# Thirteen tiles of rows: fetched one row at a time by SyncE, or gathered by GpSimd

**Trace summary.** How to read it: one execution, slowest core, us unless ns; L and a number is a source line. 1 busy time by engine, 2 the same in 40 slices (tenths; PEclk the granted TensorE clock), 3 DMA queues, 4 the chain that set the end, 5 groups by cost and what they waited for, 6 DMA issues and landing times.

```text
span 1991.2 us, 29247 instructions
## 1 busy us (share of the span) xinstructions
PE 1364.6 (69%) x6657; PEld 1039.4 (52%) x6657; DVE 1233.9 (62%) x4648; ACT 593.6 (30%) x1489; POOL 1484.5 (75%) x1579
## 2 busy tenths in 40 slices
PE   1756676767676766676767676766777776667676
PEld 1645655555455555454545555555555555555554
DVE  7788375656565656565656565656656565656565
ACT  2323423232323232323232232323232323232322
POOL 7777677777777777777777777777777777777774
PEclk9987779888888888888888888888888888888888
DMA  5222222222222222222222222222222222222221
GB/s 126 59 58 62 54 58 62 59 61 60 61 61 61 61 61 60 60 60 61 61 61 61 61 60 60 62 60 61 61 61 61 62 59 62 60 62 61 60 61 35
DMA packets 86325, 122.20 MB, mean 61 GB/s; under 512 B 31570, under 2 KB 60621, under 8 KB 86156
## 3 DMA queue, kind: packets, MB, share of 16 engines
q0 software_dynamic: 50144, 102.80, 19.9%
q1 hardware_dynamic: 35814, 17.52, 3.3%
q10 hardware_dynamic: 198, 0.00, 0.0%
HBM read 113.76 MB, written 6.40 MB: 60 GB/s over the span
## 4 chain that ended last, share of the span: by engine, by line
POOL 65%; issue 22%; DVE 8%; PE 3%; ACT 1%; DMA 1%; DVEq 0%; SPq 0%; ACTq 0%; POOLq 0%
POOL rows L706 33%; POOL rows_other L706 32%; PE agg L1696 1%; DVE work L1354 1%; DVE codes L1351 1%; DVE onehot L1181 1%; PE msg L1723 1%; DMA work<-in_src_dram 0%; DVE root_a L1255 0%; PE msg L1841 0%; DVE messages_T L1197 0%; PE turn L1778 0%; ACT sums_room L774 0%; PE gates L1762 0%; DVEq L1188 0%
## 5 line engine op out<-in xcount | busy, mean ns | idle before, releaser
L706 POOL DMA_INDIRECT rows<-in_x_dram,src_T x857 | 812.0, 948 | 265.6 <-issue 260.3
L706 POOL DMA_INDIRECT rows_other<-in_x_dram,src_T x675 | 636.9, 944 | 205.8 <-issue 205.8
L1696 PE MATMUL agg<-onehot,rows 128*128 128x128 f32 x1714 | 289.2, 331 | 262.7 <-DMA rows<-in_x_dram,src_T 260.9
L1723 PE MATMUL msg<-sums_room,w_type 128*128 128x320 f32 (+1 forms) x1552 | 431.8, 433 | 19.4 <-issue 18.1
L1230 DVE SCALAR_TENSOR_TENSOR sums_room<-turn,x_turned 128x128 f32<-128x128 f32 x696 | 145.8, 282 | 459.7 <-PE turn L1742 459.7
L1696 PEld LDWEIGHTS agg<-onehot,rows 128*128 128x128 f32 x1714 | 260.9, 237 | 284.3 <-issue 283.3
L1696 PE MATMUL agg<-onehot,rows_other 128*128 128x128 f32 x1350 | 225.8, 328 | 245.0 <-DMA rows_other<-in_x_dram,src_T 244.0
L1723 PEld LDWEIGHTS msg<-sums_room,w_type 128*128 128x128 f32 x1552 | 296.7, 199 | 125.6 <-issue 31.5
L1696 PEld LDWEIGHTS agg<-onehot,rows_other 128*128 128x128 f32 x1350 | 202.9, 233 | 261.1 <-issue 261.0
L774 ACT ACTIVATE sums_room<-agg 128x512 f32<-128x512 f32 x293 | 173.2, 591 | 387.2 <-PE agg L1696 384.6
L1181 DVE TENSOR_TENSOR onehot<-code_T,codes 128x640 f32<-128x640 f32 (+1 forms) x294 | 245.0, 863 | 20.6 <-PE agg L1696 20.5
(11 more groups left out here) (217 smaller groups left out, 1334.4 us busy)
## 6 DMA issues: line engine op xcount, KB each, us to landing
w_hh_rows<-in_x_dram SPq DMA_DIRECT2D x1664, 0.5 KB
rows<-in_x_dram,src_T POOLq DMA_INDIRECT x857, 2.5
rows_other<-in_x_dram,src_T POOLq DMA_INDIRECT x675
x_ring<-in_x_dram SPq DMA_DIRECT2D x97, 64.0 KB, 1.9
out_dram<-out_tile SPq DMA_DIRECT2D x97, 64.0 KB
work<-in_dst_dram SPq DMA_DIRECT2D x1, 609.4 KB
work<-in_src_dram SPq DMA_DIRECT2D x1, 609.4 KB
work<-in_edge_type_dram SPq DMA_DIRECT2D x1, 609.4 KB
```

Source lines behind the costliest of these rows:

```text
L706: nc.gpsimd.indirect_dma_start(out=to, out_offset=None, in_=x[:, :], in_offset=bass.IndirectOffsetOnAxis(ap=index, axis=0),).then_inc(done ...
L1696: last = nc.tensor.matmul(agg[c][:, ds(offs[c][k] * TYPES, CODES)], tile_rows, onehot[c][:, k, :], start=False, stop=True, skip_group_chec ...
L1723: nc.tensor.matmul(msg[:, 0:cols], w_type[:, t, :], sums[:, t, 0:cols], start=t == 0, stop=False, skip_group_check=True)
```

**Timings so far.**

- measured, median of 3: 1990.36 us
- profiled execution: 1992.94 us, span 1991.2 us
- GpSimd (POOL) busy: 1484.5 us, 75% of the span
- TensorE (PE) busy: 1364.6 us, 69%
- VectorE (DVE) busy: 1233.9 us, 62%
- ScalarE (ACT) busy: 593.6 us, 30%
- chain that ended last: POOL 65%, issue 22%, DVE 8%, PE 3%
- gathers at L706: 857 into `rows`, 675 into `rows_other`, 17 and 17 into two buffers of the early rounds
- SyncE's row transfers (L610): 1664 of 0.5 KB
- DMA engines: mean 61 GB/s; GpSimd's queue 19.9% of their time, SyncE's 3.3%

**Computes.**

```python
all_msgs = einsum('nh,thd->ntd', x, message_W) + message_b      # 8 edge types
msg = all_msgs[src, edge_type]
messages = segment_sum(msg, dst, num_segments=12500)
gi = messages @ gru_w_ih.T + gru_b_ih
gh = x @ gru_w_hh.T + gru_b_hh
r, z = sigmoid(i_r + h_r), sigmoid(i_z + h_z)
n = tanh(i_n + r * h_n)
out = layernorm(x + (1 - z) * n + z * x)
```

**Patch.** The thirteen tiles are gathered by GpSimd in their turn, as all others are. SyncE's fetches, the loads of their indices, ScalarE's operation that made byte addresses of the indices, and their semaphores and constants go. TensorE takes the tiles of a group in order, all from the one buffer.

```diff
-    SYNC_STEPS, SYNC_FIRST, SYNC_SHARE = (6,), EARLY + 9, (1, 2)
-    SYNC_PLACES = (7, 15, 11)
...
-        sync_rooms = [w_hh_rows[:, 0, :], w_hh_rows[:, 1, :]]
...
-            def sync_rows(r, behind):
-
-                if (r, behind) not in SYNC_SHARES:
-                    return
-                m, begin, end = SYNC_SHARES[r, behind]
...
-                for a in range(begin, end, LOADED):
-                    _, numbers = nc.values_load_multi_w_load_instructions(
-                        sync_index[0:1, m % 2, a:min(a + LOADED, end)], engines=[sp.engine], min_val=0,
-                        max_val=(NODES - 1) * ROW_BYTES,
-                        skip_runtime_bounds_check_because="first bytes of rows, whose numbers the gathers take")
-                    for p, first in enumerate(numbers, a):
-                        sp.dma_start(sync_rooms[m % 2][p:p + 1, :].bitcast(U8),
-                                     x_bytes[ds(first, ROW_BYTES)].rearrange("(o n) -> o n", o=1)).then_inc(sync_fetched[m % 2], 16)
...
                 for r in range(EARLY + 1, LAST):
                     load_x(r)
-                    sync_rows(r, 0)
                     store_out(r - LAG - 1)
-                    sync_rows(r, 1)
...
                     for k in range(start, start + n):
-                        if k - start in fetched_tiles(r, c):
-                            continue
                         a = column(r, k)
...
-                    if n == 0:
-                        act.wait_ge(fields_ready, 1)
-                        nc.scalar.activation(sync_src[0:ROWS, :], src_words[:, SYNC_SLOT * P:(SYNC_SLOT + 1) * P], ACT.Copy,
-                                             scale=float(ROW_BYTES)).then_inc(sync_src_ready, 1)
...
-                left_out = sum(len(fetched_tiles(q, c)) for q in alike)
-                return (0 if other(r) else (EARLY - 2) * EARLY_GROUPS[c]) + len(alike) * GROUPS[c] - left_out
+                return (0 if other(r) else (EARLY - 2) * EARLY_GROUPS[c]) + len(alike) * GROUPS[c]
...
-                apart = fetched_tiles(r, c)
-                for k in [k for k in range(n) if k not in apart] + apart:
+                for k in range(n):
                     if r == LAST:
                         pe.wait_ge(gathered_last[start + k], 16)
                     tile_rows = place[:, start + k, :]
-                    if k in apart:
-                        m = SYNC_ROUNDS.index(r)
-                        tile_rows = sync_rooms[m % 2]
-                        pe.wait_ge(sync_fetched[m % 2], (m // 2 + 1) * P * 16)
```

More of the change, by code:

```diff
@@ L9 @@
 I32 = mybir.dt.int32
-U8 = mybir.dt.uint8
 ALU = mybir.AluOpType
@@ L67, in gnn_kernel @@
     SAMPLE = 16
-    ROW_BYTES = 4 * P
-    SYNC_STEPS, SYNC_FIRST, SYNC_SHARE = (6,), EARLY + 9, (1, 2)
-    SYNC_PLACES = (7, 15, 11)
[L71 to L103, removed]
     REACH = (P + SPAN + SAMPLE) // SAMPLE
@@ L249, in gnn_kernel @@
         assert TYPES * END_COLS + P <= (EARLY + 4) * P
-        x_bytes = x.rearrange("n d -> (n d)").bitcast(U8)
-        sync_src = w_ih_rows[:, 1, :].bitcast(I32)
-        sync_index = bias_part[1][0:1, :].bitcast(I32).rearrange("o (s e) -> o s e", e=P)
-        sync_rooms = [w_hh_rows[:, 0, :], w_hh_rows[:, 1, :]]
         def sets(name, cols, dt=F32):
@@ L351, in gnn_kernel @@
         fields_copied = sem("fields_copied")
-        sync_src_ready = sem("sync_src_ready")
-        sync_index_in = [sem(f"sync_index_in{s}") for s in range(2)]
-        sync_fetched = [sem(f"sync_fetched{s}") for s in range(2)]
         tiles_first_ready = sem("tiles_first_ready")
@@ L447, in gnn_kernel @@
         assert offset_lots[-1][1] + offset_lots[-1][2] == SPARE_TILE + 1
[L449 to L455, removed]
         def other(r):
@@ L585, in store_out @@
                 sp.dma_start(out[ds(j * P, n), :], out_tile[s][0:n, :]).then_inc(out_stored, 16)
-            def load_sync_index(m):
-                row = row_of(SYNC_ROUNDS[m], sync_place(SYNC_ROUNDS[m]))
-                sp.dma_start(sync_index[0:1, m % 2, :], sync_src[row:row + 1, :]).then_inc(sync_index_in[m % 2], 16)
-            def sync_rows(r, behind):
-                if (r, behind) not in SYNC_SHARES:
-                    return
-                m, begin, end = SYNC_SHARES[r, behind]
[L596 to L603, removed]
-                for a in range(begin, end, LOADED):
-                    _, numbers = nc.values_load_multi_w_load_instructions(
-                        sync_index[0:1, m % 2, a:min(a + LOADED, end)], engines=[sp.engine], min_val=0,
-                        max_val=(NODES - 1) * ROW_BYTES,
-                        skip_runtime_bounds_check_because="first bytes of rows, whose numbers the gathers take")
-                    for p, first in enumerate(numbers, a):
-                        sp.dma_start(sync_rooms[m % 2][p:p + 1, :].bitcast(U8),
-                                     x_bytes[ds(first, ROW_BYTES)].rearrange("(o n) -> o n", o=1)).then_inc(sync_fetched[m % 2], 16)
             def round_(r):
```

**Estimate beforehand.** The prediction took GpSimd's gather queue to bound the kernel: thirteen more gathers at 1.2485 us each add 16.2 us to 1990.4 us, giving 2006.6 us, with 2004.8 to 2008.8 us as the range.

**After the run.** The edit cost 0.75% of the run time.

| | before | after |
|---|---|---|
| measured, median of 8 | 1990.16 us | 2005.41 us (2003.19 to 2007.48) |
| ratio, after to before | | 1.0075, 95% interval 1.0064 to 1.0086 |
| profiled execution, its span | 1991.2 us | 2001.2 us |
| GpSimd's gathers into `rows`, `rows_other` | 857, 675 | 857, 688 |

The account below looks back on a forecast made before the run.

Parts of the forecast that it names:

- TensorE, VectorE and ScalarE have slack, so that time added to GpSimd reaches the end: Packed part: GpSimd never waits there, while TensorE lost 212.1 and 202.4 us waiting for rows between 500 and 1900 us.
- Thirteen gathers at 1.2485 us each, 16.2 us: GpSimd's queue, ahead of its last gather: each added gather costs its full interval, 0.94 us busy plus 0.30 us issue.
- SyncE's transfers cost the gathers nothing: GpSimd's gather intervals: 1.2485 us beside SyncE's transfers, 1.2487 us after the last of them, so removing them gains nothing.
- The prediction's rival: SyncE's traffic lengthens GpSimd's issue gaps; 1545 intervals 10.5 ns shorter would return 16.2 us; 0.03 for no change.
- The tail keeps its length: Behind the last gather, 1966.88 to 1991.2 us before the change: work and length stay the same.
- small terms within 2 us: One tile matmul without its own semaphore wait, one ScalarE preparation operation gone, the tail's granted clock: together within 2 us.

**Why the prediction was right, and where a step of it was loose.**

**The main cause.** A round is the work on one tile of 128 nodes. Behind the first gather of round 11, and to its last, GpSimd issues one gather (the fetch of one tile of 128 rows) every 1.25 us and waits for nobody, so each gather given to it ahead of the last round lengthens the kernel by that interval. In the profiles, from the first gather of round 11 to the last of all, the kernel before took 1723.04 us and the changed one 1739.43: 16.39 us for thirteen gathers, 1.26 us each. With the changed kernel's thirteen gathers left out, and nobody fetching those tiles (TensorE multiplied what lay in the buffer), the kernel took 1989.63 us against 1990.50 for the kernel before on the same chip (ratio 0.9994, interval 0.9984 to 1.0003). With the thirteen gathers added to the kernel before and all of SyncE's fetches kept, it took 2007.17 us. With 84 of the changed kernel's gathers left out it took 1900.72 us. On that chip the changed kernel took 2005.34 us with one ScalarE operation more, whose result nobody reads: 104.62 us for 84 gathers, or 1.245 us for each.

**TensorE, VectorE and ScalarE have slack, so that time added to GpSimd reaches the end: right.** TensorE waited 213.2 and 211.7 us for gathered rows between 500 and 1900 us after the change. Even with one gather less in 84 rounds, that is with shorter rounds, it waited 179.3 and 175.5 us between 500 and 1800 us, and GpSimd did not wait for it after 242.46 us. GpSimd sets the pace up to the last gather of round 96, not up to its very last one: in the kernel before, the chain of work that ended last leaves it at 1945.63 us, when 17 gathers for the last round are still to come (start us, us, what).

```profile
1944.38 0.94 POOL rows_other L706
1945.33 0.31 issue
1945.63 2.58 DMA rows_other<-in_x_dram,src_T
1948.21 0.14 issue
1948.34 2.48 PE agg L1696 x10
```

All thirteen gathers lie ahead of that point, so the sum doesn't change.

**Thirteen gathers at 1.2485 us each, 16.2 us: right.** Measured were 15.25 us by the medians, with 12.7 to 17.1 us by the interval, so the difference of 1.0 us lies within the noise; in the part of the profile that GpSimd paces it was 16.39 us.

**SyncE's transfers cost the gathers nothing: right for the interval between gathers.** With 1664 row transfers and without them the part from the first gather of round 11 to the last took nearly the same: 1723.04 and 1723.00 us without the thirteen gathers, and with them 1739.99 us against 1739.43 and 1739.15. For the whole kernel it is settled less well: with neither the fetches nor the gathers it was 0.9 us faster than before, with both 1.8 us slower than without the fetches. Both point the same way, and both are small beside the scatter of single runs, over 3 us. By the interval of the first comparison a price of up to 3.2 us isn't excluded; one of 16 us, by which the change would have come out even, is. The prediction's rival shared that price out among 1545 intervals. That is every gather into the two buffers after the change, with those of the early rounds; only 1379 intervals before the change, and 1392 after it, lie in the part that GpSimd paces, so each would have had to shrink by some 12 ns (an estimate: 16.2 us by 1392), not 10.5. The mean interval there was 1.2495 us before and 1.2496 us after.

**The tail keeps its length, small terms within 2 us: its work did, its length in the single executions did not.** In the two profiles the part behind the last gather was 24.32 us and 20.98 us, a difference of 3.34 us. The sixteen matmuls that apply the message weights make 1.61 us of it: they took 5.30 us before, where the granted clock over the 6 us around them was 0.72 (which mixes the levels of 1.2 and 2.4 GHz), and 3.69 us after, at 1.00, the level of 2.4 GHz. It isn't the change's doing, for the changed kernel with the one more ScalarE operation has 5.38 us there again, at 0.72. They also started 0.89 us behind the last gather before and 0.13 us after, 0.76 us less; in the 6 us in which TensorE multiplies the last tiles of round 96 and its gates, the granted clock was 0.53 before and 0.72 after (us, PE busy, granted clock, DMA share, GB/s).

```profile
1948.30:1954.30 6.00, 5.96 (x18) 0.53 0.21 55
```

```profile
1961.50:1967.50 6.00, 5.83 (x21) 0.72 0.21 55
```

The last 0.97 us lie behind SyncE's issue of the last store, which comes 3.63 us before the end of the span before the change and 2.65 us after it; all work between those matmuls and that store takes the same. The last stores, before and then after (start us, us, instruction):

```profile
1987.57 0.34 SPq L585 DMA_DIRECT2D out_dram<-out_tile  x1
```

```profile
1998.55 0.34 SPq L532 DMA_DIRECT2D out_dram<-out_tile  x1
```

What lengthens the last store in one execution and not in the other is open. The first gather of round 11, where GpSimd waits for TensorE, was 3.05 us earlier in the changed kernel's profile; what moves it is open, and kernels with and without the change's edits overlap there too. So that one profile, 10.0 us longer than the profile of before, understates what the change costs.

**What SyncE's fetches had cost SyncE.** In the 5.11 us that SyncE took to issue sixteen rows, GpSimd issues four gathers of 128 rows each. But SyncE had that time to spare: before the change it waited 1108.2 us for output tiles that it was to store, and the kernel with neither the fetches nor the gathers took the same time within the noise. The row of SyncE's waits in the kernel before (line, awaited; total us, times, longest us), then a place of its timeline (start, us, instruction):

```profile
SPq L585 <- DVE out_tile L1303: 1108.2, 98, 24.4
```

```profile
1723.81 5.11 SPq L610 DMA_DIRECT2D w_hh_rows<-in_x_dram  x16
```

That is 0.32 us for a row, and by that some 41 us of SyncE for a tile (an estimate: 128 such rows), to save 1.25 us of GpSimd. A trade as lopsided as this one paid here because SyncE had time to spare and GpSimd set the pace. The Trainium skill, "DMA: Bandwidth & Descriptors", in "Issuing engines are not separate DMA queues", says that DMAs of several engines end on the same 16 DMA engines, and that using several "will only save the time on the sequencer it takes to initiate the DMA, which is usually small relative to the DMA itself". That the time of initiating is what is saved shows in these runs: 1.25 us of GpSimd for each gather. No run here tests on which DMA engines the transfers end. That it is small does not hold for these gathers, and there the measurement decides: one took 1.25 us of GpSimd beside 2.5 us from issue to landing on the page of the profile, and as the landings overlap with the gathers behind them, the issue set the kernel's pace.

**What to carry to other kernels.**

Find the engine that never waits: if its gaps are all "issue" and another engine waits for what it makes, an operation added to it costs its interval (here 1.25 us, not the 0.94 us of busy time), and one taken from it gives that back, whatever the shares of busy time say. An engine with time to spare may then do the same work at thirty times the cost and still shorten the kernel, as SyncE did here (41 us for a tile against 1.25). Compare profiles part by part, with a mark that both traces share, since the difference of two single spans (10.0 us here) can be a third off from that of the medians (15.25 us).

**What was not expected.**

- TensorE's granted clock in the last 25 us differs from execution to execution: the sixteen matmuls that apply the message weights took 5.30, 3.69, 5.26, 5.38, 5.38 and 5.38 us in the six kernels' profiles.
- The first gather of round 11 starts anywhere between 240.79 and 243.91 us in six kernels that are all but the same up to there. GpSimd waits for TensorE there; what sets the time is open.
- The interval between gathers, 1.25 us, was untouched by 1664 transfers of SyncE, and it was the same with 15 gathers to a round as with 16.
